# Three cross-attention layers and a decoder: the front layers' pairs in a pipeline, the second layer norm in two banks, one wait moved

## What was changed

Three things. In the front layers TensorE's loop over pairs gets four more rounds: in round u it also turns the probabilities of pair u-3 and forms the sums of pair u-4; ScalarE follows in the same order, VectorE one round earlier, and the context's mask is multiplied in later (half of the pairs after the values, half behind the first step's start). The second layer norm is turned into two banks, one for each half of the features; ScalarE takes the first, VectorE the second. The wait for the last front outputs stands after the first pair's transposes instead of before them.

```diff
@@ TensorE, front layers
+                def front_turned(u):
+                    for b in range(NB):
+                        name = f"tr{b}"
+                        pe.wait_ge(prob_ready, at.at("prob", (n * NU + u) * NB + b + 1))
+                        bank = fill(at, name)
+                        for j in range(KJ):
+                            ins = pe.transpose(bank[0:KR, j * S:(j + 1) * S],
+                                               fprob[NB * u + b][0:S, j * KR:(j + 1) * KR], ident[0:S, 0:S])
+                        done(ins, name)
+                        turned_probs[u, b] = at.n[name]
+
+                def front_sums(u):
+                    if n == 0 and u == 0:
+                        pe.wait_ge(ctx_loaded, 16 * NU)
+                    for b in range(NB):
+                        if n != 1:
+                            pe.wait_ge(taken[f"tr{b}"], at.emptied(f"tr{b}", turned_probs[u, b]))
+                        else:
+                            pe.wait_ge(prob_ready, at.at("prob", (n * NU + u) * NB + b + 1))
+                        project(at, f"sum{b}", [fctxN[u][:, b, j, :] for j in range(KJ)],
+                                [probT[:, b, j, u * S:(u + 1) * S] for j in range(KJ)])
+                        summed[u, b] = at.n[f"sum{b}"]
...
-                for u in range(NU):
+                for u in range(NU + 4):
                     if u + 1 < NU:
                         front_query(u + 1)
-                    front_keyed(u)
-                    if u > 0:
+                    if u < NU:
+                        front_keyed(u)
+                    if 0 <= u - 1 < NU:
                         front_scores(u - 1)
-                front_scores(NU - 1)
+                    if n != 1 and 0 <= u - 3 < NU:
+                        front_turned(u - 3)
+                    if u - 4 >= 0:
+                        front_sums(u - 4)
@@ TensorE, first pair
-            for name in FRONT_OUT:
-                pe.wait_ge(taken[name], Place(START).emptied(name, 0))
...
             normed(at, 0, "proj0")
+            for name in FRONT_OUT:
+                pe.wait_ge(taken[name], at.emptied(name, 0))
             emptied(at, "proj0")
@@ TensorE, second layer norm of a step
-                    normed(at, 1, "proj0", between=None if final else lambda: self_sums(at, 0))
+                    halves = [fill(at, f"proj{k}") for k in range(EK)]
+                    for b in range(NB):
+                        if b == 1 and not final:
+                            self_sums(at, 0)
+                        pe.wait_ge(tn_ready, at.at("tn", NB + b + 1))
+                        for k in range(EK):
+                            ins = pe.transpose(halves[k][:, b * S:(b + 1) * S], tn[:, b, k * P:(k + 1) * P], ident[0:S, 0:S])
+                            if b == 1:
+                                done(ins, f"proj{k}")
...
-                    emptied(at, "proj0")
+                    emptied(at, "proj0", "proj1")
                     chunked(at, f_1, tnT, (0, 1))
@@ ScalarE, front layers
+                    if 0 <= u - 1 < NU:
                         front_softmax(u - 1)
-                front_softmax(NU - 1)
+                    if n != 1 and 0 <= u - 3 < NU:
+                        front_turned(u - 3)
+                    if u - 4 >= 0:
+                        front_sums(u - 4)
@@ ScalarE, second layer norm
-                    normed(at, tnT, pre, "proj0")
+                    bank = filled(at, "proj0")
+                    act.activation(tnT[:, 0, :], bank[:, 0:T2], ACT.Identity, scale=pre[:, 0, 0:1], bias=pre[:, 1, 0:1])\
+                        .then_inc(taken["proj0"], 1)
@@ VectorE, front layers
-                for u in range(NU):
+                for u in range(NU + 3):
                     if u + 2 < NU:
                         front_query(u + 2)
-                    front_maxima(u)
-                    if u > 0:
+                    if u < NU:
+                        front_maxima(u)
+                    if 0 <= u - 1 < NU:
                         front_probabilities(u - 1)
-                front_probabilities(NU - 1)
+                    if n != 1 and 0 <= u - 2 < NU:
+                        front_turned(u - 2)
+                    if u - 3 >= 0:
+                        front_sums(u - 3)
...
+                if n == 2:
+                    dve.wait_ge(fmask_loaded, 16 * NU)
+                    for u in range(NU // 2):
+                        masked_context(u)
@@ VectorE, end of the first pair's start
+            for u in range(NU // 2, NU):
+                masked_context(u)
@@ VectorE, second layer norm
                     normed(at, tw, batches=(1,))
+                    bank = filled(at, "proj1")
+                    dve.wait_ge(loaded["small"], (l + 1) * (16 * SMALL))
+                    dve.tensor_scalar(tnT[:, 1, :], bank[:, 0:T2], pre[:, 0, 1:2], pre[:, 1, 1:2], ALU.mult, ALU.add)\
+                        .then_inc(taken["proj1"], 1)
                     if not final:
                         self_maxima(at, 4)
                         self_probabilities(at, 3)
```

More of the change, by code:

```diff
@@ L92, in attention_layers @@
     CA_OUT = Q_END + CV_FILLS
-    FF_OUT = CA_OUT + 1 + FC // 2
+    FF_OUT = CA_OUT + 2 + FC // 2
     PROBS = 6
@@ L825, in _ @@
+                turned_probs, summed, valued = {}, {}, {}
                 front_query(0)
-                for u in range(NU):
+                for u in range(NU + 4):
                     if u + 1 < NU:
                         front_query(u + 1)
-                    front_keyed(u)
-                    if u > 0:
+                    if u < NU:
+                        front_keyed(u)
+                    if 0 <= u - 1 < NU:
                         front_scores(u - 1)
-                front_scores(NU - 1)
+                    if n != 1 and 0 <= u - 3 < NU:
+                        front_turned(u - 3)
+                    if u - 4 >= 0:
+                        front_sums(u - 4)
@@ L833, in _ @@
                 pe.wait_ge(front_loaded[n], 16 * FRONT_DMAS[n])
-                before = dict(at.n)
-                valued = {}
-                if n != 1:
-                    for u in range(NU):
[L838 to L845, removed]
@@ L846, in _ @@
-                if n == 0:
-                    pe.wait_ge(ctx_loaded, 16 * NU)
                 if n == 1:
@@ L851, in _ @@
                     for b in range(NB):
[L853 to L861, removed]
+                        pe.wait_ge(taken[f"sum{b}"], at.emptied(f"sum{b}", summed[u, b]))
                     if n != 1:
@@ L1216, in _, with front_turned, front_sums @@
                 act.wait_ge(front_q_loaded[n], 16 * FRONT_Q_DMAS)
+                def front_turned(u):
+                    bank = filled(at, "tr0")
+                    copy(probT[:, 0, :, u * S:(u + 1) * S], bank[0:KR, 0:KJ * S].rearrange("p (j s) -> p j s", j=KJ))\
+                        .then_inc(taken["tr0"], 1)
+                def front_sums(u):
+                    bank = filled(at, "sum0")
+                    copy(fcT[u][:, 0:S], bank[:, 0:S]).then_inc(taken["sum0"], 1)
                 front_query(0)
-                for u in range(NU):
+                for u in range(NU + 4):
                     if u + 1 < NU:
                         front_query(u + 1)
-                    front_keyed(u)
-                    if u > 0:
+                    if u < NU:
+                        front_keyed(u)
+                    if 0 <= u - 1 < NU:
                         front_softmax(u - 1)
-                front_softmax(NU - 1)
+                    if n != 1 and 0 <= u - 3 < NU:
+                        front_turned(u - 3)
+                    if u - 4 >= 0:
+                        front_sums(u - 4)
                 act.wait_ge(front_loaded[n], 16 * FRONT_DMAS[n])
[L1226 to L1233, removed]
                 if n != 1:
@@ L1459, in _, with masked_context @@
             dve.wait_ge(setup_done, 1)
+            def masked_context(u):
+                pair_ctx = ctxT[:, u * NB * S2:(u + 1) * NB * S2]
+                dve.scalar_tensor_tensor(pair_ctx, fcmask[u].rearrange("p b s -> p (b s)"), 0.0, pair_ctx,
+                                         ALU.not_equal, ALU.mult).then_inc(ctx_masked, 1)
             at = Place(FRONT_LOOP)
@@ L1515, in _, with front_turned, front_sums @@
                 dve.tensor_copy(fwkT.rearrange("p k c -> p (k c)"), bank[:, 0:EK * C]).then_inc(taken["sum1"], 1)
+                def front_turned(u):
+                    bank = filled(at, "tr1")
+                    dve.tensor_copy(probT[:, 1, :, u * S:(u + 1) * S],
+                                    bank[0:KR, 0:KJ * S].rearrange("p (j s) -> p j s", j=KJ)).then_inc(taken["tr1"], 1)
+                def front_sums(u):
+                    bank = filled(at, "sum1")
+                    dve.tensor_copy(fcT[u][:, S:T2], bank[:, 0:S]).then_inc(taken["sum1"], 1)
                 front_query(0)
                 front_query(1)
-                for u in range(NU):
```

(11 more changed lines are left out.)

## What the kernel has to compute

```python
x = _L0_xattn_ref(x, ctx_512, ...)   # x + softmax(Q K^T / sqrt(256)) V Wo, over 375 context rows
x = _L1_xattn_ref(x, ctx_512, ...)   # softmax along the queries (axis 1), then x + pred, layer norm
x = _L2_xattn_ref(x, ctx_512, ...)   # as the first, with other weights
x = _L3_xattn_ref(ctx_512, x, ...)   # six decoder layers:
def step(t, p):
    tn = _ln(t, norm_g, norm_b)
    t = _mha(tn, tn, skv, sq, sow, sob, tgt_mask) + t
    tn = _ln(t, norm_g, norm_b)
    t = _mha(src, tn, ckv, cq, cow, cob, src_mask) + t
    tn = _ln(t, pg, pb)
    t = t + (jax.nn.relu(tn @ w1 + b1) @ w2 + b2)
    return (t, None)
```

## Where the time went without the edit

| | |
|---|---|
| measured, median of 3 runs | 2809.52 us (2804.11 to 2809.72) |
| profiled execution | 2804.24 us, span 2802.4 us, mean granted clock 0.991 |
| PE busy | 2731.8 us (97%) |
| DVE busy | 1689.6 us (60%) |
| ACT busy | 1278.5 us (46%) |
| POOL busy | 1170.6 us (42%) |

### One profiled run, no edit

One profiled execution on the slowest core, in us unless ns is written; L12 is line 12 of the kernel. 1 busy time (PEld: TensorE's weight loads), 2 busy tenths in 40 slices (PEclk: granted clock), 3 DMA queues, 4 the chain that ended last, 5 costly groups with the idle time before them and its releaser, 6 DMA issues.

```text
span 2802.4 us, 64343 instructions
## 1 busy us (share of the span) xinstructions
PE 2731.8 (97%) x24290; PEld 2296.8 (82%) x24290; DVE 1689.6 (60%) x6337; ACT 1278.5 (46%) x4195; POOL 1170.6 (42%) x1452
## 2 busy tenths in 40 slices
PE   8789999999999999999999999999999999999988
PEld 7678888888888888888888888888888888888877
DVE  3546566566576566565665665665765665656644
ACT  3334444454454454454444544544544544444443
POOL 2324435345445344444344453444444433433433
PEclk9899999999999999999999999999999999999999
DMA  6353433434434426335236335335343344332330
GB/s 204 116 157 121 138 87 136 138 102 171 148 100 144 116 90 206 95 132 157 69 125 195 90 136 161 93 111 181 107 150 106 114 138 119 110 98 84 99 88 5
DMA packets 178841, 346.00 MB, mean 123 GB/s; under 512 B 18333, under 2 KB 142822, under 8 KB 169446
## 3 DMA queue, kind: packets, MB, share of 16 engines
q1 hardware_dynamic: 168454, 195.08, 24.2%
q0 software_dynamic: 10080, 146.81, 14.3%
HBM read 303.18 MB, written 38.67 MB: 122 GB/s over the span
## 4 chain that ended last, share of the span: by engine, by line
PE 85%; POOL 6%; DVE 5%; issue 2%; ACT 1%; DMA 0%; DVEq 0%; SPq 0%; POOLq 0%; ACTq 0%
PE proj L727 19%; PE sum L1090 16%; PE score L727 14%; PE proj L747 8%; PE sum L727 6%; PE sum L747 5%; PE score L938 3%; PE proj L1111 3%; PE sum L962 3%; POOL rstd L624 2%; PE proj L1048 2%; PE tr L1048 1%; POOL stage_parts L590 1%; PE tr L949 1%; PE tr L1090 1%
## 5 line engine op out<-in xcount | busy, mean ns | idle before, releaser
L677 POOL TENSOR_TENSOR prob<-prob,rtotal 128x375 f32<-128x375 f32 x672 | 543.8, 812 | 583.8 <-DVE rtotal L1738 582.6
L1170 ACT ACTIVATE prob<-prob,negmax 128x375 f32<-128x375 f32 (+1 forms) x686 | 417.9, 609 | 390.8 <-DVE negmax L1729 370.1
L1090 PE MATMUL sum<-pT,ctx 32*128 32x224 f32 (+1 forms) x4608 | 500.4, 358 | 1.1 <-DVE qcT L1719 1.1
L1090 PE MATMUL tr<-pT,ctx 32*128 32x224 f32 (+1 forms) x4608 | 500.3, 358 | 0.0
L1090 PEld LDWEIGHTS sum<-pT,ctx 32*128 32x128 f32 (+1 forms) x4608 | 417.1, 185 | 53.5 <-issue 46.1
L1729 DVE CUSTOM_DVE_ANT_0 prob<-score,cbias 128x375 f32<-128x375 f32 x672 | 357.7, 532 | 135.6 <-PE score L727 131.3
L1090 PEld LDWEIGHTS tr<-pT,ctx 32*128 32x128 f32 (+1 forms) x4608 | 417.1, 185 | 0.0
L1747 DVE STREAM_TRANSPOSE pT<-prob 128x384 f32<-128x384 f32 x672 | 373.1, 558 | 0.7 <-issue 0.7
L727 PE MATMUL score<-ctx_parts,qc_high 128*128 128x376 f32 x1344 | 369.3, 356 | 3.4 <-DVE negmax L1729 3.4
L631 POOL TENSOR_TENSOR prob<-prob,rtotal 112x448 f32<-112x448 f32 x192 | 179.3, 934 | 408.3 <-DVE rtotal L1595 408.3
L1262 ACT ACTIVATE prob<-prob,negmax 112x112 f32<-112x112 f32 x768 | 287.6, 380 | 80.5 <-DVE negmax L1613 80.5
(11 more groups left out here) (305 smaller groups left out, 5177.9 us busy)
## 6 DMA issues: line engine op xcount, KB each, us to landing
w_vq_parts<-sa_v_parts POOLq DMA_DIRECT2D x24, 2048.0 KB, 8.3
w_kf<-ff_w SPq DMA_DIRECT2D x48, 1024.0 KB, 7.0
w_kf_parts<-sa_k_parts POOLq DMA_DIRECT2D x23, 2048.0 KB, 9.2
w_vq_parts<-sa_q_parts POOLq DMA_DIRECT2D x23, 2048.0 KB, 9.2
ctx<-ctx SPq DMA_DIRECT2D x192, 176.0 KB
stage<-sa_kv SPq DMA_DIRECT2D x24, 512.0 KB, 3.9
sa_v_parts<-stage_parts SPq DMA_DIRECT2D x12, 1024.0 KB, 5.0
sa_q_parts<-stage_parts SPq DMA_DIRECT2D x12, 1024.0 KB, 4.8
```

Of the source, the lines that this page charges most:

```text
L677: pool.tensor_tensor(row, row, rtotal[:, G * SG + i:G * SG + i + 1].broadcast_to([P, S2]), ALU.mult).then_inc(prob_ready, 1)
L1090: ins = pe.matmul(bank[:, 0:HT * R], ctx4[keys_of, m // (HALVES // NB), j, :], pT[keys_of, m % 2, :, j * R:(j + 1) * R], start=j == 0, sto ...
L1170: act.activation(o, i, ACT.Exp, bias=negmax[0:rows, col:col + 1], scale=scale, accum_out=total[0:rows, col:col + 1]).then_inc(exp_ready, 1)
```

## Measured

Change in run time: -1.1%.

The kernel after takes 2778.34 us (median of four runs, 2772.79 to 2781.07) against 2809.33 us before; the ratio is 0.9891, with an interval of 0.9872 to 0.9911, so 25 to 36 us less, 31 us by the medians. The forecast was 2790 us, between 2780 and 2801 us: the direction was right, the gain was 31 us instead of 20 us, and the time lies just under the range.

The account below looks back on a forecast made before the run. TensorE, busy 97% of the span, was taken to bound the kernel, so only its waits or clock could give time. Terms 10 + 4 + 5 + 1 = 20 us gave 2790 us, between 2780 and 2801 us.

Parts of the forecast that it names:

- The second layer norm: In the 24 decoder layer-pairs, two banks recover 10 us of TensorE's 11.4 us wait for ScalarE to take out the turned norm.
- the moved wait: At the first pair, moving the wait gives about 1 us.
- front layer 2: It has no transposes and its order on TensorE and ScalarE stays; no gain was counted.
- The clock in front layers 1 and 3: Sums after idle gaps run slowly (161 against 125 ns, granted clock 0.83); 2.5 us gained per layer, 5 us in all.
- The waits in front layers 1 and 3: Transposes and sums pipelined into TensorE's waits for probabilities (4.8 us) and copies (2.2 us) save 4 of 7 us.
- The rival: VectorE, held by TensorE's transposes, copies late: 0.6 us more wait in each of 24 pairs, about 2815 us; slower: chance 0.04.

## Review

### Why the prediction was right in direction and too small in size

The forecast was 20 us less: 10 us by the second layer norm in the 24 steps, 4 us by shorter waits and 5 us by the clock in front layers 1 and 3, 1 us by the moved wait, and nothing in front layer 2 (the three front layers run ahead of the 24 steps and are counted from 1). The change measured 31 us less (25 to 36 us), and the time, 2778.34 us, lies 1.7 us under the forecast's range of 2780 to 2801 us. The two profiled executions differ by 31.4 us: 13.7 us in front layers 1 and 3, 3.8 us in front layer 2, 1.1 us at the moved wait, 13.0 us in the steps, and 0.2 us the other way elsewhere.

**The main cause of the gain is TensorE's first 160 us, not the 24 steps.** With the pipeline, the later mask and the moved wait alone the kernel took 2787.04 us against 2806.15 us, 19.1 us less (15.2 to 23.6 us); with the second layer norm alone it took 2797.73 us, 8.4 us less (5.6 to 12.9 us). The forecast had them the same size, 10 us and 10 us. Most of the front's part is front layers 1 and 3 (13.7 us): the pipeline over the pairs put work into TensorE's waits there, and with the waits went the low clock behind them.

**Front layer 2: the step that failed.** The forecast put nothing here, since the layer has no transposes and its order on TensorE and ScalarE stays. The order did stay, but from the first to the last transposes of the layer's inputs by TensorE the trace of the kernel before has 54.39 us and that of the kernel after 50.55 us, 3.8 us less. GpSimd splits decoder weights meanwhile, in rounds that follow their own loads, about 11 us apart, and where they meet VectorE is an accident of the timing. Before, a VectorE multiply of 0.51 us took 2.39 us beside a subtraction on GpSimd, which held up the last maxima and with them TensorE (a wait of 4.25 us), and the last normalisation, two instructions of 0.7 us together, took 3.52 us. When front layer 1 got 6.6 us shorter, the rounds fell elsewhere and stretched less: two multiplies took 1.59 and 1.35 us, the last normalisation 1.46 us. In the kernel before with unread transposes put into front layer 1's waits, which brought layer 2 forward by 4 us as well, the same stretch took 54.90 us. With GpSimd's rounds held away from these instructions it takes 48.96 us in the kernel before and 48.93 us in the kernel after: without the collisions the change is worth nothing there. So these 3.8 us are luck; without them the time would lie inside the range, at about 2782 us (an estimate, 2778.3 and 3.8 us). The Trainium skill, page "SBUF — State Buffer", section "Who interferes with whom", says that a VectorE instruction with two SBUF inputs contends with a GpSimd instruction that reads SBUF, that the shared ports are an exclusive lock, and that whoever issues first has them for its whole instruction. The trace agrees: the multiply starts 0.33 us after GpSimd's subtraction and ends 0.36 us after it (79.60 and 79.24 us), not after its own 0.51 us.

**The clock in front layers 1 and 3: mis-sized.** 2.5 us per layer were counted, from the sums alone (161 ns a record behind the idle time, 125 ns elsewhere). The transposes that stand between the idle time and the sums were slow too: 15 of them took 4.0 us in each layer, at a granted clock of 0.50 in front layer 3. The forecast's 0.83 was read over 140 to 160 us, where the sums fill less than half; over 142 to 150 us the clock was 0.71. Transposes that nothing reads, put into the idle time of the kernel before, shortened what follows by 3.5 us in one layer and 3.3 us in the other, 6.8 us where 5 were counted, and the kernel by 5.2 us (2.2 to 7.6 us), although every wait was kept. So the idle time, 3.4 and 4.6 us in the two layers, was paid for twice: once as idle time, once as a granted clock of 0.63 and 0.70 over the 14 and 17 us that begin around its largest wait (1.00 over the later transposes and sums after the change).

**The waits in front layers 1 and 3: mis-sized, less so.** 4 of 7 us were counted. TensorE's idle time around these transposes fell from 8.0 us to 2.3 us, 5.7 us; the 8.0 us include the idle time ahead of the last scores (0.26 and 0.80 us), which the forecast left out. It also kept too much of VectorE's and ScalarE's chain on the path; the sums of a pair cover most of it. Layers 1 and 3 together gained 13.7 us where 9 us were forecast.

**The second layer norm: right.** The forecast read 11.4 us of waiting for ScalarE to take the turned norm out, in 24 places, and counted on 10 us of it. With the norm in two banks 1.0 us of that wait is left, and the 10 us lie within what was measured. The rival, that VectorE, held up by TensorE's transposes, would deliver its copies late and cost 0.6 us in each step, did not come: VectorE's half takes 0.51 us beside ScalarE's 0.54 us, and no later wait grew. Its price did not add up either: 24 times 0.6 us are 14.4 us, which taken from 20 us still leaves a gain, to about 2804 us and not the 2815 us given.

**The moved wait: right.** 1 us was forecast; the stretch from front layer 3's values to the first pair's transposes fell from 11.01 us to 9.95 us. It was not run alone.

**The steps of the profiled run: luck of the clock.** The 24 steps of the kernel after are 13.0 us shorter in its trace, those with the norm alone 9.5 us. The difference lies in the last step, which is the same program in both kernels. Its rows with the norm alone,

```profile
2707.83 4.66 PE L727 MATMUL sum<-tnT,c_q 128*128 128x224 f32 x16 [1.15 <-ACT tnT L1252]
...
2777.42 8.82 PE L727 MATMUL proj<-tnT,w_kf 128*128 128x224 f32 x32 [0.81 <-DVE tnT L1789]
```

and those of the kernel after, behind waits of the same length:

```profile
2686.91 3.26 PE L727 MATMUL sum<-tnT,c_q 128*128 128x224 f32 x16 [1.15 <-ACT tnT L1261]
...
2754.86 6.46 PE L727 MATMUL proj<-tnT,w_kf 128*128 128x224 f32 x32 [0.81 <-DVE tnT L1808]
```

The granted clock around these rows, by stretches of 10 us, fell to 0.83 and 0.66 with the norm alone and stayed at 1.00 in the kernel after. The kernel before has 4.88 and 8.58 us there, so some 3.7 us of the 31.4 us belong to this one execution and not to the change.

**What stays open.** Why the clock held through the last step in that execution is open. It is 5.5 us faster than the median, at a mean granted clock of 0.997, where the other three runs have 0.993 to 0.994; that they lost the clock in the last step is likely but not shown. The medians (8.4 and 19.1 us for the parts, 31 us for the whole) add up within their intervals.

### What to carry to other kernels

Idle time on TensorE is to be priced with the work behind it: read the granted clock over the stretch that follows, and the rate of every group in it, not of the largest group alone. Where an engine's rounds run on a schedule of their own (here GpSimd's, by its loads), look for single instructions that take several times their usual length: they say what a shift in time can win or lose, and a change that shifts the timeline moves those too. A term is put at nothing only when such instructions have been looked for in the stretch that is said to stay. To part clock from waiting, fill the idle time with work that nothing reads and see whether the following rows get shorter.

### What the runs showed of the hardware

Behind waits of 1.9 and 1.2 us in front layer 1, and of 2.9 and 1.0 us in front layer 3, the granted clock stood at 0.63 and 0.70 over 14 and 17 us; with 29 and 38 unread transposes in these waits it stood at 1.00 in both. Such waits do not cost the clock every time: in the last step, behind the same waits of 2.54 and 1.15 us, it fell to 0.83 over 10 us in the traces of six kernels and stayed at 1.00 in that of the kernel after.

VectorE's instructions are stretched by GpSimd in their own recorded length (0.51 to 2.39 us), so that no wait for GpSimd shows: only the unusual length of one row gives it away. Not every instruction is: the maxima and reciprocals that VectorE ran beside the same kind of GpSimd subtraction kept their 0.27 and 0.17 us.
